# GpSimd's bias operations moved, image 1's statistics taken from X, and fp32 transposes set singly between long products

## The diff under test

It has these parts: (1) on TensorE the four transposes to `back` stand singly ahead of the first four taps of the depthwise unit, or of the first four pointwise products, and the four norm transposes stand singly between products of the last two chunks of a block's last tile; (2) the bias operation of GpSimd comes two or three steps later (none later in the last image), and packing of signs comes earlier in steps with t == 1; (3) image 1 is loaded at once behind image 0, and its statistics are taken from X, 12 of 32 chunks before the first step; the 36 operations that make the diagonals of the depthwise weights go from VectorE to ScalarE; (4) small inputs go through ScalarE's DMA queue, with a semaphore each for what waits; (5) the last chunk's statistics come at step 16 instead of 20, the spread of the group goes to another PSUM bank, the variance comes one step later after the last chunk, and root and scale operations are put in one place two steps after the variance.

```diff
 STEPS = NB * NT
 MEAN_AT = 7
 TOTAL = STEPS * (NI + 1)
-LAST_STAT = 20
-MEANS_FREE = 7
+LAST_STAT = 16
+MEANS_UNIT = 4
...
 
+def bias_step(q, i):
+
+    step = unit_step(q, i)
+    return step + (0 if q == NI - 1 else 2 if q == NI - 2 or step % NT == 0 else 3)
+
...
 def stat_step(p, n):
 
     if p == 1:
-        return n * (LAST_STAT + 1) // (NB * KC)
+        return (n - EARLY_STATS) * (LAST_STAT + 1) // (NB * KC - EARLY_STATS)
     return STEPS * (p - 1) + LAST_STAT + 1 - NB * KC + n
 
 
-STATS = by_step((stat_step(p, n), (p, n)) for p in range(1, NI) for n in range(NB * KC))
+STATS = by_step((stat_step(p, n), (p, n)) for p in range(1, NI) for n in range(NB * KC)
+                if p > 1 or n >= EARLY_STATS)
 
 
 def returned(step):
...
                 for i in range(PARTS[b]):
                     load(0, b, i)
-
             sp.dma_start(table[1:ND + 1, :], dic).then_inc(table_in, 16)
-            sp.wait_ge(zero_ok, 1)
-            sp.dma_start(table[0:1, :], zero_row).then_inc(table_in, 16)
-            stream(1, 0)
-            stream(1, 1)
-            sp.wait_ge(dve_setup, 5)
-            for n, b in enumerate(ORDER):
-                sp.wait_ge(stat_bn, KC * (n + 1))
+            sp.wait_ge(act_setup, KC + 2)
+            for b in ORDER:
                 for i in range(PARTS[b]):
+                    sp.wait_ge(loaded[b][i], 16)
                     load(1, b, i)
...
                 for p, n in STATS.get(step + 1, []):
-                    if p > 1 or n > 1:
+                    if p > 1:
                         stream(p, n)
...
@@ -436,16 +442,21 @@
                         pack(q, i)
                 if 0 < g <= BLOCKS and t == 0:
                     gather(g - 1)
+                if t == 1:
+                    for q, i in UNITS.get(step + 1, []):
+                        if i:
+                            pack(q, i)
                 if 0 < g < BLOCKS and t == 1:
                     add_squares(g, 3)
                 if g + 1 < BLOCKS:
                     if t >= 2:
                         add_squares(g + 1, t - 1)
                     low(g + 1, t)
-                for q, i in UNITS.get(step + 1, []):
-                    if i:
-                        pack(q, i)
-                for q, i in UNITS.get(step, []):
+                if t != 1:
+                    for q, i in UNITS.get(step + 1, []):
+                        if i:
+                            pack(q, i)
+                for q, i in BIASES.get(step, []):
                     add_bias(q, i)
 
 
@@ -453,11 +464,18 @@
         def _(act):
             a = nc.scalar
 
...
+
+            act.wait_ge(pool_setup, 4)
+            for k in range(KC):
+                for tap in range(9):
+                    a.activation(diag[:, k, tap], ident16[:], ACT.Copy,
+                                 scale=wds[:, k, tap:tap + 1], saturate=False).then_inc(diag_ok, 1)
 
...
@@ -561,7 +584,7 @@
                 for q, i in UNITS.get(step + 1, []):
                     if i == 0:
                         signs(q, i)
-                if p + 1 < NI and s == LAST_STAT + 4:
+                if p + 1 < NI and s == LAST_STAT + 5:
...
 
                 b, k = ORDER[n // KC], n % KC
                 if p and n == 0:
                     dve.wait_ge(stat, (p - 1) * STAT_STEPS + 1)
-                if p:
-                    dve.wait_ge(streamed[n % 2], 16 * ((p - 1) * NB * KC // 2 + n // 2 + 1))
+                if p > 1:
+                    dve.wait_ge(streamed[n % 2], 16 * ((p - 2) * NB * KC // 2 + n // 2 + 1))
                     x_n = x_next[:, n % 2]
                 else:
-                    dve.wait_ge(loaded[b][k * PARTS[b] // KC], 16)
-                    x_n = X[:, 0, k, px(b)]
+                    dve.wait_ge(loaded[b][k * PARTS[b] // KC], 16 * (p + 1))
+                    x_n = X[:, p, k, px(b)]
                 v.bn_stats(bn6[:, k, b, :], x_n).then_inc(stat_bn, 1)
 
...
-            diagonals()
+            for n in range(EARLY_STATS):
+                chunk_stats(1, n)
...
                 p, s = step // STEPS, step % STEPS
@@ -793,42 +807,35 @@
                     group_means(p + 1)
                 if after == 3:
                     group_spread(p + 1)
-                if after == 4:
+                if after == 5:
                     group_variance(p + 1)
-                if after == 5:
-                    root_inverse(p + 1)
-                if after == 6:
-                    norm_scale(p + 1)
+                for q, i in UNITS.get(step - 1, []):
+                    round_lower(q, i)
                 for q, u, m in PRODUCTS.get(step - 1, []):
                     finish(q, u, m)
-                for q, i in UNITS.get(step - 1, []):
-                    round_lower(q, i)
-                if after == 3:
-                    group_square(p + 1)
-                if after == 5:
-                    root_quotient(p + 1)
-                if after == 6:
-                    norm_shift(p + 1)
                 if g < BLOCKS:
                     if t == NT - 1:
                         take_norm(g)
                     top(g, t)
                 if p and s == MEAN_AT:
                     stream_mean(p - 1)
-                if after == 5:
-                    root_refined(p + 1)
                 if returned(step):
                     keep(*returned(step))
-                if after == 3:
-                    group_second(p + 1)
-                if after == 6:
-                    norm_scaled(p + 1)
                 if g < BLOCKS:
                     where(g, t)
                 if returned(step):
                     residual(*returned(step))
-                if after == 5:
+                if after == 3:
+                    group_square(p + 1)
+                    group_second(p + 1)
+                if after == 7:
+                    root_inverse(p + 1)
+                    root_quotient(p + 1)
+                    root_refined(p + 1)
                     root_halved(p + 1)
+                    norm_scale(p + 1)
+                    norm_shift(p + 1)
+                    norm_scaled(p + 1)
                 if g < BLOCKS and t == NT - 1:
                     choose(g)
...
 
             def spreads(p):
                 pe.wait_ge(stat, p * STAT_STEPS + 3)
-                t_.matmul(dwp[0][:, KC:2 * KC], group_mean[:], spread[:], start=True,
+                at_least(pe, mid_ok, 2 * ((p - 2) * CS + MEANS_UNIT + 2))
+                t_.matmul(dwp[1][:, 0:KC], group_mean[:], spread[:], start=True,
                           stop=True).then_inc(stat_mm, 1)
 
-            def norms(g):
+            def begin_norms(g):
 
                 pe.wait_ge(acc, 3 * g + 3)
                 at_least(pe, sel_ok, KC * (g - 1))
-                for t in range(NT):
-                    last = t_.transpose(misc[:, t * P:(t + 1) * P], sq_sum[:, g % 2, t * P:(t + 1) * P],
-                                        ident[:])
-                last.then_inc(norm_ok, 1)
+
+            def norm(g, t):
+
+                ins = t_.transpose(misc[:, t * P:(t + 1) * P], sq_sum[:, g % 2, t * P:(t + 1) * P], ident[:])
+                if t == NT - 1:
+                    ins.then_inc(norm_ok, 1)
 
             def products(g, t, chunks):
 
@@ -882,9 +892,13 @@
                     if t == 0:
                         pe.wait_ge(hi_ok, KC * g + k + 1)
                         pe.wait_ge(lo_ok, KC * g + k + 1)
+                    if t == NT - 1 and k >= KC // 2:
+                        norm(g, 2 * (k - KC // 2))
                     g_h, g_l = g_hi[:, g % 2, k, px_t], g_lo[:, g % 2, k, px_t]
                     t_.matmul(sim[t % 2][:], g_h, dT_hi[:, k], start=(k == 0), stop=False)
                     t_.matmul(sim[t % 2][:], g_h, dT_lo[:, k], start=False, stop=False)
+                    if t == NT - 1 and k >= KC // 2:
+                        norm(g, 2 * (k - KC // 2) + 1)
                     last = t_.matmul(sim[t % 2][:], g_l, dT_hi[:, k], start=False, stop=(k == KC - 1))
                 if chunks[-1] == KC - 1:
                     last.then_inc(sim_ok, 1)
@@ -901,15 +915,19 @@
                                      start=True, stop=True)
                 last.then_inc(kept_ok, 1)
 
-            def transpose_back(g, k):
+            def begin_back(g, k):
+
                 if k == 0:
                     spread_kept(g)
                     pe.wait_ge(gathered[g % 2], gathers(g))
                 at_least(pe, x1_ok, KC * g + k)
-                for t in range(NT):
-                    last = t_.transpose(back[:, t * P:(t + 1) * P], rows[:, g % 2, t, k * P:(k + 1) * P],
-                                        ident[:])
-                last.then_inc(back_ok, 1)
+
+            def transpose_back(g, k, t):
+
+                ins = t_.transpose(back[:, t * P:(t + 1) * P], rows[:, g % 2, t, k * P:(k + 1) * P],
+                                   ident[:])
+                if t == NT - 1:
+                    ins.then_inc(back_ok, 1)
 
             def stream_mean(q):
```

(69 more changed lines are left out.)

## The program it belongs to

```python
def _L0_conv_ref(x, negative_dict):
    f_norm = x / jnp.linalg.norm(x, axis=1, keepdims=True)
    d_norm = negative_dict / jnp.linalg.norm(negative_dict, axis=1, keepdims=True)
    sim = jnp.einsum('bchw,nc->bnhw', f_norm, d_norm)
    dist = (1.0 - sim) * 0.5
    apm = jnp.min(dist, axis=1, keepdims=True)
    index = jnp.argmin(dist, axis=1)
    replace_map = (apm < THRESHOLD).astype(x.dtype)
    restructured = jnp.transpose(negative_dict[index], (0, 3, 1, 2))
    return x * (1.0 - replace_map) + restructured * replace_map

def _L1_conv_ref(x, w_dw, w_pw, ...):          # signs of x and of the weights
    out = depthwise 3x3 of sign(x) with sign(w_dw), then batchnorm
    out = pointwise of sign(out) with sign(w_pw), then batchnorm
    return out

# _gn: GroupNorm, 32 groups, no affine
x = x + _L0_conv_ref(_gn(x), L0_conv_negative_dict)
x = x + _L1_conv_ref(_gn(x), ...)
```

## The kernel as it stood

| | before |
|---|---|
| time, median of 3 runs | 2854.07 us (2849.81 to 2857.67) |
| the profiled execution: time, span | 2860.53 us, 2858.6 us |
| TensorE busy | 2671.5 us (93%) |
| VectorE busy | 2438.8 us (85%) |
| ScalarE busy | 2186.4 us (76%) |
| GpSimd busy | 2186.9 us (77%) |
| chain that ended last | TensorE 67%, VectorE 18%, issue 5%, GpSimd 4%, DMA 4% |

### One profiled run, no edit

One profiled execution on the slowest core, in us unless ns is written; L12 is line 12 of the kernel. 1 busy time (PEld: TensorE's weight loads), 2 busy tenths in 40 slices (PEclk: granted clock), 3 DMA queues, 4 the chain that ended last, 5 costly groups with the idle time before them and its releaser, 6 DMA issues.

```text
span 2858.6 us, 44265 instructions
## 1 busy us (share of the span) xinstructions
PE 2671.5 (93%) x13695; PEld 1384.6 (48%) x13936; DVE 2438.8 (85%) x5355; ACT 2186.4 (76%) x3234; POOL 2186.9 (77%) x2189
## 2 busy tenths in 40 slices
PE   1888999999999999999999999999999999999987
PEld 0444455454545545454554545455454554555542
DVE  7897988889898888989888898888989888887754
ACT  3568787787877878788787878778787787877853
POOL 2668878787878878787787877878777887878852
PEclk9899999999999999999999999999999999999999
DMA  7433556555556565565565655655655655644333
GB/s 287 159 126 115 180 195 204 194 192 207 199 184 212 192 207 201 183 222 185 190 219 181 222 188 196 212 185 194 205 198 176 214 193 204 206 137 170 109 118 118
DMA packets 249275, 534.58 MB, mean 187 GB/s; under 512 B 22721, under 2 KB 22721, under 8 KB 249026
## 3 DMA queue, kind: packets, MB, share of 16 engines
q1 hardware_dynamic: 208082, 397.50, 39.1%
q0 software_dynamic: 40960, 134.25, 15.7%
HBM read 397.45 MB, written 135.27 MB: 186 GB/s over the span
## 4 chain that ended last, share of the span: by engine, by line
PE 67%; DVE 18%; issue 5%; POOL 4%; DMA 4%; ACT 2%; SPq 0%; DVEq 0%; POOLq 0%; ACTq 0%
PE dwp L928 13%; PE pwp L945 13%; PE sim L886 11%; PE sim L888 11%; PE sim L887 11%; PE back L910 6%; DMA x_next<-in_x 3%; DVE bn L636 2%; DVE quot L673 2%; DVE back L731 2%; DVE X L739 2%; DVE X L755 2%; DVE tops L704 2%; PE misc L872 1%; POOL rows L421 1%
## 5 line engine op out<-in xcount | busy, mean ns | idle before, releaser
L421 POOL DMA_INDIRECT rows<-table,row_at x512 | 492.4, 962 | 415.3 <-DVE row_at L723 288.6
L886 PE MATMUL sim<-dT_hi,g_hi 128*128 128x512 f16 x2048 | 780.6, 381 | 18.8 <-DVE top_at L709 10.8
L887 PE MATMUL sim<-dT_lo,g_hi 128*128 128x512 f16 x2048 | 780.0, 381 | 0.0
L888 PE MATMUL sim<-dT_hi,g_lo 128*128 128x512 f16 x2048 | 779.7, 381 | 0.0
L493 ACT ACTIVATE sq_ring<-X,aff_q 128x512 f32<-128x512 f32 x512 | 411.8, 805 | 466.5 <-POOL sq_sum L383 466.5
L390 POOL TENSOR_TENSOR g_lo<-g_ring,g_hi 128x512 f16<-128x512 f32 x512 | 593.2, 1159 | 118.3 <-ACT g_hi L486 115.3
L928 PE MATMUL dwp<-plane,diag 128*128 128x512 bf16 x2304 | 547.4, 382 | 17.5 <-POOL plane L413 10.8
L704 DVE MAX8 tops<-sim 128x8 f32<-128x512 f32 x512 | 356.6, 696 | 214.7 <-PE sim L888 212.9
L945 PE MATMUL pwp<-mid,pw 128*128 128x512 fp8e4 x2048 | 483.7, 379 | 14.8 <-DVE lower L746 2.6
L500 ACT ACTIVATE g_sel<-X,aff 128x512 f32<-128x512 f32 x512 | 411.3, 803 | 46.3 <-DVE back L731 46.3
L486 ACT ACTIVATE g_hi<-X,aff_g 128x512 f16<-128x512 f32 x512 | 410.0, 801 | 10.0 <-PE sim L888 10.0
(11 more groups left out here) (93 smaller groups left out, 2969.1 us busy)
## 6 DMA issues: line engine op xcount, KB each, us to landing
x_next<-in_x SPq DMA_DIRECT2D x480, 256.0 KB, 5.6
X<-in_x SPq DMA_DIRECT2D x96, 1024.0 KB, 6.8
out<-X SPq DMA_DIRECT2D x96, 1024.0 KB, 6.1
X<-in_x SPq DMA_DIRECT2D x64, 512.0 KB, 5.8
out<-X SPq DMA_DIRECT2D x64, 512.0 KB, 3.2
rows<-table,row_at POOLq DMA_INDIRECT x512, 5.6
rows<-in_L_conv_negative_dict SPq DMA_DIRECT2D x1, 1024.0 KB, 6.0
X<-in_L_conv_w_pw SPq DMA_DIRECT2D x1, 1024.0 KB, 7.7
```

Of the source, the lines that this page charges most:

```text
L421: pool.indirect_dma_start(rows[:, g % 2, t, :], None, table[:, :], bass.IndirectOffsetOnAxis(row_at[:, g % 2, t:t + 1], 0)).then_inc(gathe ...
L886: t_.matmul(sim[t % 2][:], g_h, dT_hi[:, k], start=(k == 0), stop=False)
L887: t_.matmul(sim[t % 2][:], g_h, dT_lo[:, k], start=False, stop=False)
L888: last = t_.matmul(sim[t % 2][:], g_l, dT_hi[:, k], start=False, stop=(k == KC - 1))
```

## Timing with the edit

Run time stayed within half a per cent, up by 0.45%.

The changed kernel took 2867.34 us (median of 5; 2865.63 to 2867.93) against 2854.07 us in the runs beside it: ratio 1.0045, 95% interval 1.003 to 1.006, so it is slower by about 13 us, half a per cent. Its profiled execution has a span of 2866.2 us. VectorE's busy time falls by 120 us (2438.8 to 2319.0), and yet the kernel is longer.

A forecast was written before the change was run, and what follows sets the result against it. TensorE was taken to set the pace, busy 653.92 of 672 us in the steady stretch. The sum 2854 - 12 - 13 - 30 gave about 2800 us, lowered to 2790 for some hidden weight loading; range 2695 to 2838 us.

The forecast's parts named there:

- the way to the other side: Strongest case for a slower kernel: VectorE's select waits for later transposes, ending at about 2870 us; slower given 0.08.
- The late select: VectorE's select, slack about 0.59 us a step, waits for later transposes: 0.27 us in half of 512 steps, 69 us.
- the likelier reading: On TensorE, a transpose's 0.108 us is streaming, not weight loading, so interleaving gains nothing; the other reading got 35%.
- the possible 138 us: On TensorE, if half a transpose's time is weight load hidden by long products, 2560 x 0.054 us come back; chance 35%.
- The start: Before the steady stretch: about 12 us from VectorE's diagonals, 10 to 15 us from image 0's waits on the streamed chunk.
- The quotient: VectorE waits 4 to 5 us per image, thought for ScalarE's root; two steps between return 15 times 2 = 30 us.

## Review

### Why the prediction was wrong

The prediction was 2790 us, range 2695 to 2838, faster; the kernel took 2867.34 us against 2854.07 us.

**The main cause.** The single norm transposes end too late. Once in each block of four tiles VectorE has to reduce the four transposed norms before TensorE may write the spread flags into the same PSUM bank. In a run ahead of the last six similarity products, the transposes leave VectorE those products' time; set singly between them, the last ends one product before the tile does, and TensorE stands for the reduction in 127 of 128 blocks (82.5 us visible, 35.5 us in 30 waits before). With the norms alone put back in a run the changed kernel took 2777.61 us, 90 us less, which is 90 / 128 = 0.70 us a block. The kernel before with the norms alone set singly took 2931.12 us, 76 us more. Still single, but between the first six products of the tile, they cost next to nothing (2780.93 us).

**The step that failed.** The prediction weighed the single setting only as a price on TensorE's stream and, as the way to the other side, named a later select in VectorE. It left out the loop TensorE, VectorE, TensorE at the norms and so put it at nothing: it did not ask who needs the fourth norm transpose next and how much time was left. The trace of before had the answer: in the median block VectorE ended the reduction 0.40 us ahead of the flags, of which 0.15 us are needed. Single setting brings the last norm 1.08 us later (1.41 us behind the first instead of 0.33), which leaves about 0.83 us to stand for; in the median block the flags do come 1.04 us behind the last similarity product instead of 0.22. The waits that the kernel before had at this place (25 in the steady part, 29.5 us) are another matter: 13 of them come once an image, 1.7 us each by the starts, after VectorE was held up at the quotient told of below.

**The late select: a real cost, priced too high.** It was put at 69 us, 0.27 us in half of the 512 steps, with the last transpose four products later. Ahead of a depthwise unit it is three (0.98 us from the first to the last transpose instead of 0.33, so 0.65 us and not 0.86). VectorE's select did wait for the single transposes, 303.8 us in all, but most of that cost TensorE nothing. Putting these transposes in a run as well took the kernel from 2777.61 to 2745.90 us, so they cost 32 us; TensorE's visible wait for the rounded depthwise sums fell with them, from 30.1 to 2.9 us. Up to half of the 32 us may come from the run's place ahead of the product that needs those sums, rather than from the select; no run separates the two.

**Transposes and weight loads: the likelier reading held.** The prediction gave 65% to the reading that 0.108 us of a transpose is streaming that a long product cannot hide, from the 0.43 us between a run's start and the product behind it. After the change a single transpose still takes 0.11 us from its start to the product's. No part of the possible 138 us came. Whether the 0.11 us are streaming or loading the runs do not tell; they show that a long product hides none of them.

**The start: right in kind.** Put at 12 + 13 = 25 us for the diagonals and the streamed chunks; the first mean came 32.0 us earlier. Up to 16 us of that (an estimate) can be TensorE's clock, granted at 0.93 up to there before and at 1.00 after, which the sum had no term for. The end was left out of the sum: from the last mean to the end it took 81.0 us instead of 102.1, another 21 us. Which of the edits at either end gives how much was not tried separately.

**The quotient: near in size by luck, for another reason.** The prediction took the 4 to 5 us that VectorE stands at the quotient in each image for a wait for ScalarE's root and counted 30 us. (The quotient is a VectorE operation on 128x4 elements, one of the chain that makes the root and the scale of the next image's norm.) With the rest of the change and all transposes in runs, the 15 images between first and last mean took 2465.4 us instead of 2526.9, 61.5 us less. Putting VectorE's root, quotient and scale operations back to their old place, with ScalarE's root four steps early, made the kernel 40 us slower (2785.76 against 2745.90 us), 33.5 us of it between first and last mean. So the root was not what they waited for. The other 28.0 of the 61.5 us belong to the rest of the change; none of its other edits was tried alone. In the kernel before, the timeline of one quotient beside GpSimd reads:

```profile
2529.88 0.17 DVE L669 RECIPROCAL quot<-root 128x4 f32<-128x4 f32 x1
...
2530.46 1.17 POOL L390 TENSOR_TENSOR g_lo<-g_ring,g_hi 128x512 f16<-128x512 f32 x1
2530.54 4.54 DVE L673 TENSOR_TENSOR quot<-var,quot 128x4 f32<-128x4 f32 x1
...
2531.59 1.12 POOL L399 TENSOR_SCALAR X<-X,bn_b 128x1024 f32<-128x1024 f32 x1
...
2532.69 1.26 POOL L383 TENSOR_TENSOR sq_sum<-sq_sum,sq_ring 128x512 f32<-128x512 f32 x1
...
2533.91 1.15 POOL L390 TENSOR_TENSOR g_lo<-g_ring,g_hi 128x512 f16<-128x512 f32 x1
...
2535.01 0.28 POOL L409 COPY plane<-plane 128x132 bf16<-128x132 bf16 x1
```

The root was already read by the reciprocal at 2529.88. The quotient, four elements a partition, starts 0.08 us into the first of four GpSimd operations that follow each other without a gap and ends at 2535.08, as the fourth ends at 2535.06; a short copy has just begun. It is the rule: the 60 times that an operation of the root and the scale took over 0.3 us in the kernel before, it ended within 0.06 us of a GpSimd operation. At the new place none takes that long, and GpSimd is idle beside nearly all of them. After the change the same operation takes 0.161 us at the median, 3.993 us before. The Trainium skill's "SBUF — State Buffer", section "SBUF: two separate sides", says that VectorE and GpSimd share one pair of ports as an exclusive lock, also for a VectorE operation with two inputs in SBUF against a GpSimd operation that reads SBUF, and that the other blocks fully; the 4.54 us here agree, though they last through four GpSimd operations and not one. That it is this port is the Trainium skill's explanation; the runs show that the delay belongs to the place beside GpSimd's work and not to the root.

**The sum of the steady part**, between first and last mean: 2526.9 us before, -61.5 without the single transposes, +32.2 for the single transposes to `back` (2497.6 us), +90.0 for the single norms (2587.6 us). With -32.0 and -21.1 us at the ends, that is the +7.6 us between the two profiled executions. The rest of the change together gave 114.6 us; the two placements of transposes took back 122.2 us, the norms three quarters of it.

### What to carry to other kernels

Before spreading a group of operations out, ask what the last of them releases and on which engine, and look in the timeline for how much time that loop has left: the operations cost TensorE the same 0.108 us wherever they stand, but norms ready about 1.1 us later, where 0.25 us were to spare, cost 0.70 us a block on average. A long busy time of a tiny operation can be a wait, as here: set its start and end beside the other engine's before naming what it waits for. And when parts of a change pull different ways, as 61 and 53 us here against 122, undo them one at a time before judging the whole.

### What the runs showed that was not expected

- A VectorE operation on 128x4 elements took 4.008 us on average beside GpSimd's stream (0.167 us in a gap of it), through several GpSimd operations in turn, and the profile counts it as busy. Part of VectorE's 2438.8 us before was this: 64.1 us for the quotient alone.
- Such delays are not confined to operations with two inputs in SBUF: a scalar multiply of 128x8 elements (`aff_g`) took 1.084 us on average with the scale operations at their old place and 0.171 us in a gap of GpSimd's work. Not every tiny operation is hit: the reciprocal ahead of the quotient, 128x4 elements with one input, took 0.163 us on average before, although it ran beside GpSimd in 15 of 16 images.
- Four fp32 transposes in a row and four set singly between products of 512 columns take TensorE the same time.
